# The place of the next tile's LayerNorm apply and quantisation in the FFN loop

**Trace summary.** One profiled execution on the slowest core, in us unless ns is written; L12 is line 12 of the kernel. 1 busy time (PEld: TensorE's weight loads), 2 busy tenths in 40 slices (PEclk: granted clock), 3 DMA queues, 4 the chain that ended last, 5 costly groups with the idle time before them and its releaser, 6 DMA issues.

```text
span 11426.2 us, 80163 instructions; the slowest of 8 cores (11395.4 to 11426.2 us)
## 1 busy us (share of the span) xinstructions
PE 5613.8 (49%) x21080; PEld 2157.8 (19%) x21080; DVE 6959.4 (61%) x17486; ACT 1100.9 (10%) x2066; POOL 100.6 (1%) x120
## 2 busy tenths in 40 slices
PE   1000156746784677467544444444444444544445
PEld 0000022212221222222112122212222212212222
DVE  5787753235325432543277776777767777677777
ACT  0000001310130022002200000000000000000000
POOL 0000000000000000000000000000000000000000
PEclk6555578868886878788777776767767767767777
DMA  3101121021102100210200000000000000000000
GB/s 65 48 30 54 51 30 30 30 52 15 37 15 52 22 30 34 41 30 30 78 12 12 11 15 11 11 12 11 12 15 12 11 11 12 15 8 15 11 11 12
DMA packets 181185, 289.77 MB, mean 25 GB/s; under 512 B 106428, under 2 KB 118972, under 8 KB 179720
## 3 DMA queue, kind: packets, MB, share of 16 engines
q1 hardware_dynamic: 63688, 237.28, 6.2%
q0 software_dynamic: 117056, 47.36, 3.6%
HBM read 247.45 MB, written 84.51 MB: 29 GB/s over the span
## 4 chain that ended last, share of the span: by engine, by line
DVE 43%; PE 30%; DVEq 12%; issue 7%; DMA 4%; ACT 1%; ACTq 1%; POOL 1%; SPq 0%; POOLq 0%
DVEq L91 12%; PE pG L958 3%; PE pG L628 2%; PE pG L753 2%; PE pA L705 2%; PE pA L607 2%; PE pB L607 2%; PE pG L735 2%; PE pEF L735 2%; PE pD L730 2%; DVE qd_g_f L443 2%; PE pC L730 2%; DVE qd_q_f L443 2%; DVE qd_xn_f L423 2%; DVE qd_q_f L469 2%
## 5 line engine op out<-in xcount | busy, mean ns | idle before, releaser
L958 PE MATMUL pG<-wdT,hqf 128*128 128x512 bf16 x2816 | 1043.1, 549 | 1166.9 <-DVE hqf L943 1166.9
L885 PE MATMUL pA<-wgT,xqf 128*128 128x512 bf16 x1536 | 646.8, 421 | 448.6 <-DVE hmid L917 239.8
L938 PE MATMUL pH<-identb,hq_t 128*128 128x128 bf16 x1408 | 180.4, 305 | 1293.5 <-DVEq L925 1293.5
L675 DVE COPY recipb<-pG 128x512 f32<-128x512 f32 x128 | 88.6, 692 | 1041.2 <-PE pG L669 1041.2
L958 PEld LDWEIGHTS pG<-wdT,hqf 128*128 128x128 bf16 x2816 | 353.0, 130 | 1800.9 <-issue 1738.6
L891 PE MATMUL pC<-wuT,xqf 128*128 128x512 bf16 x1536 | 647.2, 421 | 0.0
L726 ACT ACTIVATE union<-pA 128x512 bf16<-128x512 f32 (+1 forms) x640 | 355.5, 555 | 2695.0 <-PE pA L711 1671.1
L885 PE MATMUL pB<-wgT,xqf 128*128 128x512 bf16 (+1 forms) x1536 | 586.5, 382 | 0.0
L891 PE MATMUL pD<-wuT,xqf 128*128 128x512 bf16 (+1 forms) x1536 | 580.6, 378 | 0.0
L607 PE MATMUL pA<-union,wbuf 128*128 128x512 bf16 x1024 | 298.7, 444 | 281.4 <-DVE stag L613 121.6
L753 PE MATMUL pG<-union 128*128 128x512 bf16 x1024 | 316.6, 478 | 206.8 <-DVE xw L768 175.1
(11 more groups left out here) (163 smaller groups left out, 10702.5 us busy)
## 6 DMA issues: line engine op xcount, KB each, us to landing
xt<-x SPq DMA_DIRECT2D x128, 512.0 KB, 4.1
xmid_scr<-xw SPq DMA_DIRECT2D x64, 512.0 KB, 2.9
xt<-xmid_scr SPq DMA_DIRECT2D x64, 512.0 KB, 4.3
out<-xw SPq DMA_DIRECT2D x64, 512.0 KB, 2.9
wmb<-wmod POOLq DMA_DIRECT2D x12, 1024.0 KB, 11.8
wbuf<-wq POOLq DMA_DIRECT2D x32, 256.0 KB, 8.3
wbuf<-wk POOLq DMA_DIRECT2D x32, 256.0 KB, 6.8
wbuf<-wv POOLq DMA_DIRECT2D x32, 256.0 KB, 8.3
```

The lines of the kernel that those rows point to most:

```text
L885: self.op('T', lambda E, cc=c, o=io, w=iw, p=pGt: E.matmul(p[:, 0:w], self.xqf[:, cc, :], self.wgT[:, cc, o:o + w], start=(cc == 0), stop= ...
L958: st=(ib == 0 and c == 0), sp=lastd: E.matmul(pG[:, ha * 512:(ha + 1) * 512], self.hqf[:, k2, :], self.wdT[:, ig, ha * 512:(ha + 1) * 512] ...
```

**Timings so far.**

- time, median of 2 runs: 11517.5 us (11501.43 to 11533.56)
- the profiled execution: 11427.73 us, span of its slowest core 11426.2 us
- spans of the 8 cores: 11395.4 to 11426.2 us, granted TensorE clock 0.708 to 0.711
- busy share of the span: TensorE 49%, VectorE 61%, ScalarE 10%
- 1500 us of the FFN (7000 to 8500 us): TensorE 719.88 us busy, VectorE 1090.58 us, ScalarE 99.06 us, granted clock 0.71
- chain that ended last: VectorE 43%, TensorE 30%, VectorE's queue 12%, issue 7%, DMA 4%

**Task.**

```python
def fp4_quant_dequant(x):                 # blocks of 16 along the last dim
    scale = jnp.max(jnp.abs(xb), axis=-1, keepdims=True) / 6.0
    scale = jnp.maximum(scale, jnp.float32(1e-12))
    idx = jnp.searchsorted(_MID, jnp.abs(xb / scale))
    q = _GRID[idx] * jnp.sign(xb / scale) * scale
def fp4_linear(x, w):
    return jnp.einsum('bsk,nk->bsn', fp4_quant_dequant(x), fp4_quant_dequant(w))
# x: 32 x 2048 x 1024; gate and up: 1024 -> 2816; down: 2816 -> 1024
h = _layernorm(x, axis=-1) * (1 + cb) + sb
gate = fp4_linear(h, w_gate)
y = fp4_linear(h, w_up)
x = x + gb * fp4_linear(jax.nn.silu(gate) * y, w_down)
```

**Patch.**

`stage_b2` of the next tile (LayerNorm apply, then quantisation into `xq_t`) is emitted directly behind its `stage_b1`, before the first pair's `emit_gu_silu` and `emit_vblock`, and no longer after the first pair's `emit_vblock`. All operations and their operands stay the same; the order of VectorE's instructions changes.

```diff
--- before.py
+++ after.py
@@ -867,7 +867,8 @@
             self.drain('V')
             self.r_pH.done(chV)
             xqf_ready = chV.n
-            b1_mark = stage_b1(tc + 1) if tc + 1 < NTC else None
+            if tc + 1 < NTC:
+                xq_ready = stage_b2(tc + 1, stage_b1(tc + 1))
             pairs = [[ib for ib in (ib0, ib0 + 1) if ib < NIB]
                      for ib0 in range(0, NIB, 2)]
 
@@ -970,8 +971,6 @@
                 qdm = emit_vblock(k, gu_mark)
                 self._qdm_prev = self.qd_srcfree
                 prev = (k, qdm)
-                if k == 0 and b1_mark is not None:
-                    xq_ready = stage_b2(tc + 1, b1_mark)
             emit_htdn(*prev)
             self.wait('V', chT)
             self.waitm('V', self.r_xw.guard())
```

**Estimate beforehand.** The prediction took VectorE's serial quantisation chain to bound the FFN stage. About 328 us of idle removed, less 117 us of returning waits, gave a net 211 us and 11307 us, range 11255 to 11385 us.

**Effect.** Faster: a run takes 2.0% less time than it did.

The changed kernel takes 11251.5 us (median of 11 runs, 11202.0 to 11310.1) against 11499.7 us of the kernel before (10 runs in all, 11422.6 to 11582.1). The ratio is 0.9801, with a 95% interval of 0.9766 to 0.9836: about 2.0% faster.

The account below looks back on a forecast made before the run.

Parts of the forecast that it names:

- The first term: VectorE's idle before the FFN's first gate multiply: 368.6 us, less 40 us for last tiles; about 328 us can go.
- The two waits that come back: On VectorE per tile: apply waits about 0.65 us for rstd, first hqf copy 1.3 us more for transposes; 117 us.
- The likeliest outcome: Whole kernel time within 2% of before: chance 0.67, against 0.30 for faster by over 2% and 0.03 for slower.
- The strongest way to no gain: TensorE's 15 us gap before its second pair lowers its clock; VectorE waits about 4 us more per tile, about 11550 us.

**Why the prediction was right.**

**The main cause.** In each tile VectorE, whose serial chain sets the FFN's length, stood idle between the LayerNorm statistics of the next tile and its first gate multiply, until ScalarE had the first Silu. On one core this wait was 370.9 us over the FFN, and after the change 44.4 us. The moved block does not become shorter; part of it runs in that idle time. Of the 326.5 us that vanished from this wait, about 112 us (77.4 + 34.1) came back in front of two other operations, and the stage became 225 us shorter on that core. VectorE's busy time in the FFN is the same to 0.1 us, the first of these rows before (core 6), the second after: window; length; busy us and count of TensorE, its weight loads, VectorE, ScalarE, GpSimd; granted clock, DMA share, GB/s.

```profile
5668.80:11329.60 5660.80, 2651.77 (x10542) 1158.65 (x10753) 4160.29 (x12157) 379.39 (x632) 0.00 (x0) 0.71 0.03 12
```

```profile
5675.60:11111.10 5435.50, 2691.35 (x10542) 1171.69 (x10753) 4160.34 (x12157) 379.50 (x632) 0.00 (x0) 0.71 0.04 12
```

The Trainium skill, "Perfetto Trace Analysis", section "Optimization Strategy", advises to take the gaps on the engine that one optimises within one regime of the kernel and to find what blocks it there. The trace agrees: the gap to fill stood on VectorE, in the FFN, and ScalarE's Silu ended it (370.9 us on core 6).

**The first term, the idle that can go.** The prediction took off 40 us for the four last tiles of a sequence, which have nothing to fill the wait with, and expected 328 us to go. 370.9 - 44.4 = 326.5 us went.

**The two waits that come back.** For the copy of the transposed block the prediction added 1.3 us a tile, 78 us; its wait rose by 88.1 us, and 10.7 us of small gaps before it disappeared, so 77.4 us in all. For rstd, the LayerNorm factor that ScalarE computes from the statistics, it added 0.65 us a tile, 39 us; the wait rose by 34.1 us, about 0.61 us in 56 of the 60 tiles, and in the first tile of each sequence the apply did not wait for rstd.

**The sum.** The prediction had 328 - 117 = 211 us. On core 6 the three terms measured give 326.5 - 77.4 - 34.1 = 215 us and the stage became 225 us shorter (221 us by the medians of the cores); the rest lies in small terms that the prediction left out, among them 8.4 us less wait for the last down product (324.4 to 316.0 us). The predicted 11307 us is 211 us under the 11517.5 us that two runs of the kernel before had given. The measured ratio of 0.9801 makes 11288 us of that base, inside the range of 11255 to 11385 us. The median of 11251.5 us itself lies 3.5 us under the range: eight more runs had brought the median of the kernel before down to 11499.7 us. The likeliest outcome was "within 2%"; the ratio stands at its edge, and the interval leaves open on which side.

**TensorE's clock.** The strongest way to no gain was that the new gap in TensorE's work lowers its clock and that its slack is then used up. The first half of it happened. Windows over the second pair of gate and up, columns as above, in the kernel before (a tile in which TensorE had idled 3.47 us ahead of it):

```profile
8591.70:8598.80 7.10, 7.07 (x32) 3.04 (x32) 6.69 (x25) 0.58 (x1) 0.00 (x0) 1.00 0.00 0
```

and in the changed kernel, behind a gap of 15.05 us:

```profile
8653.30:8656.70 3.40, 3.38 (x9) 1.20 (x10) 3.18 (x10) 0.00 (x0) 0.00 (x0) 0.50 0.00 0
8656.70:8662.80 6.10, 6.02 (x25) 2.44 (x23) 5.84 (x24) 0.63 (x2) 0.00 (x0) 0.89 0.00 1
```

The clock was at its upper level (2.4 GHz) for the whole pair in that tile before, and after the gap at its lower one (1.2 GHz) in the first of the two stretches. The pair took 9.4 us instead of 7.1 us. Over the FFN the loss was smaller than in this tile: TensorE's busy time on core 6 rose from 2651.77 to 2691.35 us, 0.7 us a tile, at a mean granted clock of 0.71 in both kernels. The Trainium skill, "TensorE: Matmul & The Clock Gate", section "What's actually happening", says that the lower clock is the default and activity raises it; this trace agrees, with 0.50 behind the gap. The other half of that danger, slack used up, did not happen: the pair runs beside about 15 us of quantisation on VectorE, and TensorE still waited 5.63 us for the quantised block afterwards; VectorE's wait for the last down product did not grow (324.4 to 316.0 us).

**What else could have been the cause.** The change also moves a long wait of TensorE: the first down product no longer waits for its copy until VectorE has done the next tile's block, and the second gate and up pair waits instead (15.05 us in the tile above). With the block put behind that copy, and nothing put into the Silu wait, the wait for the copies fell from 1163.7 to 183.4 us on one core, and the stage became 93 us longer. So the earlier down product brought no gain here. With the LayerNorm apply alone moved into the wait, the stage was 162 us shorter on a core whose clock was 0.70 there (171 us were expected). An additional apply of 2.85 us a tile left the kernel before unchanged when it was put into the wait (5650 to 5663 us on the four cores at a clock of 0.709 to 0.710, with 150 us more of busy time), and lengthened the stage of the changed kernel by 175 us, though at a clock of 0.66 against 0.71.

The clock can be taken out of these comparisons. Over the cores whose mean granted clock in an execution was 0.709 or more, the median span of a core was:

| kernel | cores | median span, us |
|---|---|---|
| before, timed beside the four experiments | 98 | 11407.2 |
| before, with an additional apply in the Silu wait | 46 | 11400.8 |
| only the apply moved into the wait | 28 | 11242.2 |
| the block moved behind the copy | 50 | 11491.8 |
| changed (timed apart from the others) | 59 | 11192.3 |
| changed, with an additional apply | 20 | 11368.0 |

The changed kernel is 215 us under the kernel before, the apply alone 165 us, the block behind the copy 85 us over it, and the additional apply costs nothing in the kernel before and 176 us in the changed one, as the stage lengths say.

What the quantisation's move brings on top follows from the difference, as it was not run alone: 50 us by these spans, 63 us by the stages of one core (225 - 162). It is small because the apply had left only about 2.5 us a tile of the gap (a Silu wait of 180.5 us against 32.7 us in the changed kernel over the same tiles, 60 of them with a next tile), and because the move uncovers the wait for the transposes, 1.3 us a tile. That the apply alone brought 162 to 165 us and not 171 us was not followed further.

**What to carry to other kernels.**

Where one engine's in-order chain sets the time, look in its stage for the wait that repeats in every tile, and put independent work there that now stands elsewhere in the chain; if the work is longer than the wait, the gain is the length of that wait, not that of the work, less the waits that the work had been covering at its old place. An additional harmless operation in the suspected gap shows whether it is free: no change before, its full price once the gap is full. Longer waits on another engine, even with a lower clock behind them, were no loss here, because its results still arrived before the engine that sets the time needed them.

The same view shows the next candidates in this kernel. In nearly every tile VectorE still waits for the next tile's input ahead of its statistics (296.2 us over the FFN before, 294.2 us after, 59 waits) and for the last down product (316.0 us after). Since the chain behind the first of them now has no slack before the first multiply, an earlier input could shorten the stage; no run here tested it.

**What the runs showed of the hardware that was not expected.**

That TensorE's clock would fall behind its new gap was foreseen as the danger; not expected was how little it cost. In the tile shown the pair took 2.3 us more, but over the FFN TensorE's busy time rose by only 39.6 us in 60 tiles, and VectorE's wait for the last down product did not grow (324.4 to 316.0 us). On a chip where the granted clock of a die fell to 0.671 to 0.676, the stage of one and the same kernel (the one with the additional apply in the wait) was about 45 us longer on that die than on the other (5695 to 5706 us against 5650 to 5663 us): even a stage whose chain runs mostly on VectorE follows the clock by 0.8%, through the first Silu (waited for by 206.8 us on core 0 of the one die, 178.1 us on core 6 of the other) and the last down product (335.0 against 316.8 us).
